# A Perceiver layer on one core: first tile started between two parts of the weight preparation, and both attentions in 32-wide matmuls

## The edit

Five things change together.

- Start: Wq, Wk, Wv and the first x and context are loaded first; each engine then runs the P and S1 items of tile 0 (`EARLY`), and only then the rest of the weight preparation (`rest`), before the loop.
- First attention: the weighted sum (PV) takes each head by itself, 32 weight columns (the head's queries) and 17 moving columns (16 values and a one), where one matmul had taken four heads and 65 columns and three VectorE operations had then masked out the wrong heads. C1 gathers by fp32 matmuls with parts of the identity. The fp16 residue of the probabilities moves from GpSimd to VectorE, and exp writes its fp32 result back to PSUM.
- Second attention: AT and AV work batch by batch in tiles of 32; mask and normalization run in two pieces in place of four. The clamp (max with 1e-12) moves from VectorE to GpSimd for half of the features, and into the copy out of PSUM, now on VectorE in place of ScalarE, for the other half.
- The scaling of the three layer norms moves from VectorE to ScalarE, with a shift made on GpSimd.
- Orders of all engines and the table of banks are new, with a pipeline of other depth (`AHEAD` 2 to 1, `BEHIND` 3 to 4); the DMA queue has an order of its own.

```diff
+EARLY = {
+    "pe": """
+        P1 P2 K.0 VB.0 A.0 ST.0 VB.1 K.1 K.2 A.1 PV.0 ST.1 K.3 VB.2 VB.3 A.2 ST.2 A.3 PV.1 ST.3 PV.2 PV.3
+    """,
...
-        def turns(engine, eng, run):
+        def turns(engine, eng, run, rest=None):
+
+            early = EARLY.get(engine, [])
+            for kind, args in early:
+                run(next(item for item in ORDERS[engine] if item[:2] == (kind, args)), Tile(None, 0))
+            if rest is not None:
+                rest()
...
@@ block.gpsimd @@
-                elif kind == "ST":
...
-                    g.tensor_tensor(ps[1][:, b % 2], pf[:, b % 2], ps[0][:, b % 2], ALU.subtract)\
-                     .then_inc(*pool_at["S1"].step("plo", b))
-                elif kind == "PV":
-                    b, = arg_
-                    pool.wait_ge(*act_at["S1"].after(t, "ohi", b))
-                    g.tensor_tensor(oms[1][:, b], om[:, b % 2], oms[0][:, b], ALU.subtract)\
-                     .then_inc(*pool_at["S1"].step("olo", b))
...
+                    if kind == "N":
+                        pool.wait_ge(*pool_at["S2"].after(t, "norm", c))
+                        pool.sem_inc(passed["pool"], 1)
+                        g.tensor_scalar(f, f, FEAT_EPS, None, ALU.max).then_inc(*pool_at["S2"].step("clamp", c))
@@ block.scalar @@
-                    s.activation(pf[:, b % 2].rearrange("p k n -> p (k n)"), bank("ST", b), ACT.Exp)\
+                    act.wait_ge(*act_at["S1"].after(t, "ph", b))
+                    s.activation(bank("ST", b), bank("ST", b), ACT.Exp)\
                      .then_inc(*act_at["S1"].step("pf", b))
@@ block.vector @@
-                    v.tensor_tensor(om[:, b % 2, 0:D].rearrange("p (j d) -> p j d", j=NQ), o4[:, :, 0:64],
-                                    mo.unsqueeze(1).to_broadcast([P, NQ, 64]), ALU.mult)\
-                     .then_inc(*dve_at["S1"].step("om", b))
...
+                    v.tensor_tensor(ps[1][:, b % 2].rearrange("p k n -> p (k n)"), bank("ST", b),
+                                    ps[0][:, b % 2].rearrange("p k n -> p (k n)"), ALU.subtract)\
+                     .then_inc(*dve_at["S1"].step("plo", b))
...
-                elif kind == "N":
-                    c, = arg_
...
-                    v.tensor_scalar(fl, fl, FEAT_EPS, None, ALU.max).then_inc(*at.step("clamp", c))
+                    v.tensor_scalar(featT[:, c, i].rearrange("p h n -> p (h n)"), bank("T", c, i), FEAT_EPS, None, ALU.max)\
+                     .then_inc(*dve_at["S2"].step("feat", c, i))
@@ block.tensor @@
                 elif kind == "PV":
...
                     for j in range(NQ):
-                        p = [[ps[n][:, b % 2, j % 2, m * 256 + j // 2 * P:m * 256 + (j // 2 + 1) * P] for n in range(2)]
-                             for m in range(2)]
-                        w = [[vs[n][:, b, m, j, :] for n in range(2)] for m in range(2)]
-                        last = split_product(out[:, j * 65:(j + 1) * 65],
-                                             [(p[m][0], p[m][1], w[m][0], w[m][1]) for m in range(2)])
+                        for m in range(2):
+                            for lo_p, lo_v in ((0, 0), (0, 1), (1, 0)):
+                                for h in range(4):
+                                    lo, cols = m * 256 + j // 2 * P + SQ * h, slice(h * (DK + 1), (h + 1) * (DK + 1))
+                                    last = mm(out[SQ * h:SQ * (h + 1), j * (DK + 1):(j + 1) * (DK + 1)],
+                                              ps[lo_p][:, b % 2, j % 2, lo:lo + SQ], vs[lo_v][:, b, m, j, cols],
+                                              m == lo_p == lo_v == 0, m == 1 and lo_p == 1)
...
-                    for b in range(BT):
-                        for n in range(2):
-                            last = mm(out[:, 0:D + 2 * H], collapse[:, b], oms[n][:, b], b == n == 0,
-                                      n == 1 and b == BT - 1)
+                    w = NQ * (DK + 2)
+                    for h in range(4):
+                        for b in range(BT):
+                            last = mm(out[SQ * b:SQ * (b + 1), h * w:(h + 1) * w], ident[:, SQ * h:SQ * (h + 1)],
+                                      om[:, b].rearrange("p j d -> p (j d)"), True, True)
...
-                    for h in range(4):
-                        last = mm(out[:, h * P:(h + 1) * P], featT[:, c + 1, i, h],
-                                  featT[:, c, i, h], True, True)
-                    last.then_inc(*pe_at["S2"].step("AT", g4))
+                    for h in range(8):
+                        for b in range(BT):
+                            rows_ = slice(SQ * b, SQ * (b + 1))
+                            last = mm(out[rows_, h * SQ:(h + 1) * SQ], featT[:, 2 * n + 1, h // 4, h % 4, rows_],
+                                      featT[:, 2 * n, h // 4, h % 4, rows_], True, True)
+                    last.then_inc(*pe_at["S2"].step("AT", n))
...
-                        last = mm(out[:, h * 96:(h + 1) * 96], at_m[:, g4 % 2, h], v1[:, lo:lo + 96], True, True)
-                    last.then_inc(*pe_at["S2"].step("AV", g4))
+                    for g in range(4):
+                        for b in (2 * p, 2 * p + 1):
+                            for c in range(4):
+                                rows_, h = slice(SQ * b, SQ * (b + 1)), 4 * g + c
+                                lo = b % 2 * 512 + g * AVW
+                                last = mm(out[SQ * c:SQ * (c + 1), lo:lo + AVW], at_m[rows_, h],
+                                          v1[rows_, h * (HD + 1):h * (HD + 1) + AVW], True, True)
```

More of the change, by code:

```diff
@@ L52 @@
 FEAT_EPS = 1e-12
+AVW = 68
 WSUM_EPS = 1e-8
@@ L85 @@
     "pool": {
[L86 to L89, removed]
+        "P0": ["rstd", "shift"], "P2": ["qlo"], "P3": ["bdlo"], "P4": ["xres"],
+        "CS": ["clo"], "C1": ["wv"], "C1e": ["sum"],
+        "L2a": ["rstd", "shift"], "N": ["norm", "clamp"], "M": ["norm"],
+        "3a": ["x2b"], "3x": ["rstd", "shift"], "3h": ["v", "w"], "3S": ["d"],
     },
@@ L117 @@
-    """,
-}
-AHEAD = 2
-BEHIND = 3
+        P0@1 C1 C1e 3a@-2 P2@1 CS.0@1 P3@1 L2a 3h.0@-2 CS.1@1 3h.1@-2 CS.2@1 3S.0@-2 3S.1@-2 CS.3@1 N.1
+        3x@-1 N.0 P4@1 M.3 M.2
+    """,
+    "sp": """
+        LX LC.2 LC.0 SO@-4 LC.1 LK LC.3
+    """,
+}
+AHEAD = 1
+BEHIND = 4
+EARLY = {
+    "pe": """
+        P1 P2 K.0 VB.0 A.0 ST.0 VB.1 K.1 K.2 A.1 PV.0 ST.1 K.3 VB.2 VB.3 A.2 ST.2 A.3 PV.1 ST.3 PV.2 PV.3
+    """,
+    "dve": """
+        P0 P1 P3 K.0 A.0 VB.0 ST.0 VB.1 K.1 A.1 K.2 ST.1 K.3 A.2 VB.3 VB.2 A.3 ST.2 ST.3
+    """,
+    "act": """
+        P0x P1 P2 CS.0 CS.1 K.0 CS.2 VB.0 ST.0 VB.1 CS.3 K.1 PV.0 K.2 ST.1 K.3 VB.2 VB.3 ST.2 ST.3 PV.1 PV.2
+        OS PV.3
+    """,
+    "pool": """
+        P0 P2 CS.0 P3 CS.1 CS.2 CS.3
+    """,
+}
@@ L168, in banks_of, with last_reader @@
     first = BANKS[".".join([kind, *(str(x) for x in args)])]
-    return range(first, first + (2 if kind in ("A", "ST") else 1))
+    return range(first, first + (2 if kind in ("A", "ST", "AV") else 1))
+def last_reader(kind, args):
+    if kind == "T" and args[0] >= 2:
+        return "dve", "feat"
+    return LAST_READER[kind]
 class Tile:
@@ L200, in __new__, with later @@
         return count
+def later(*counts):
+    return max(counts, key=lambda count: count.rank)
 class Progress:
@@ L253, in bass_perceiver_layer @@
         identb = sb("identb", [P, P], BF16)
-        collapse = sb("collapse", [P, BT, P], F16)
+        half = sb("half", [P, 1])
         mask4 = sb("mask4", [P, 4, SQ], F16)
@@ L258, in bass_perceiver_layer @@
         mask_c = sb("mask_c", [P, P])
-        half = sb("half", [P, 1])
+        causal = sb("causal", [P, SQ])
         bq4c = sb("bq4c", [P, KD])
@@ L384, in block_diagonal, with head_values, merged, reader @@
                                         mask4[:].unsqueeze(1).to_broadcast([P, 2 * BT, 4, SQ]), ALU.mult)
+        def head_values(n, b):
+            return vs[n][:, b].rearrange("p m j (h d) -> p (m j h) d", h=4)[:, :, 0:DK]
+        def merged():
+            return bank("C1")[:, 0:4 * NQ * (DK + 2)].rearrange("p (h j d) -> p j h d", h=4, j=NQ)
+        def reader(kind, args, t):
+            engine, step = last_reader(kind, args)
+            return at_of[engine][stage_of(kind)].after(t, step, *args)
         def bank_read(item, turn):
+            if turn.shifted(item[2]).first and item[:2] in EARLY["pe"]:
+                before = EARLY["pe"][:EARLY["pe"].index(item[:2])]
+                return [reader(*next(i for i in reversed(before) if n in banks_of(*i)), Tile(None, 0))
+                        for n in banks_of(*item[:2]) if any(n in banks_of(*i) for i in before)]
             order = ORDERS["pe"]
@@ L399, in bank_read @@
                         break
-            return [at_of[LAST_READER[kind][0]][stage_of(kind)].after(t, LAST_READER[kind][1], *args)
-                    for (kind, args), t in waits.items()]
+            return [reader(kind, args, t) for (kind, args), t in waits.items()]
```

(140 more changed lines are left out.)

421 lines of the change are left out of this document (197 added, 224 removed), and 4 rows, old and new, of the table STEPS.

## The computation

```python
x = x + xattn(layernorm(x), ctx)      # 16 heads of 16, softmax over 257 context rows
x = x + attn(layernorm(x))            # 16 heads of 64, causal linear attention over 32 rows:
#   q, k, v = heads(x @ Wq), heads(x @ Wk), heads(x @ Wv)
#   qf, kf  = max([softmax(K t), softmax(-K t)], 1e-12)        # 128 features a head
#   o = qf (cumsum kf v) / (qf cumsum kf);  y = o @ Wo
x = x + ffn(layernorm(x))             # route to 64 slots (top 8), GRU step on the slots, read back
```

## Where the time went without the edit

| what | value |
|---|---|
| time, median of 3 runs | 1932.15 us (1931.81 to 1933.93) |
| profiled execution: its own time; span | 1928.35 us; 1926.6 us |
| TensorE matmul busy, instructions | 1792.3 us (93%), 18918 |
| TensorE weight load busy | 1415.0 us (73%) |
| VectorE busy | 1646.9 us (85%) |
| ScalarE busy | 1372.6 us (71%) |
| GpSimd busy | 1180.0 us (61%) |
| chain that ended last | PE 66%, DVE 16%, issue 7%, ACT 7% |
| mean granted clock of TensorE | 0.976 |

### Profiler output for the unedited kernel

How to read it: one execution, slowest core, us unless ns; L and a number is a source line. 1 busy time by engine, 2 the same in 40 slices (tenths; PEclk the granted TensorE clock), 3 DMA queues, 4 the chain that set the end, 5 groups by cost and what they waited for, 6 DMA issues and landing times.

```text
span 1926.6 us, 59181 instructions
## 1 busy us (share of the span) xinstructions
PE 1792.3 (93%) x18918; PEld 1415.0 (73%) x18918; DVE 1646.9 (85%) x4066; ACT 1372.6 (71%) x4078; POOL 1180.0 (61%) x1019
## 2 busy tenths in 40 slices
PE   4688999999999999999999999999999999999975
PEld 3466777877777787777778777777877777788753
DVE  4478898899889889999988999988889998988963
ACT  2376777788777778787777888777778877777742
POOL 3465666667656666675656667665666766666622
PEclk8789999999999999999999999999999999999987
DMA  6011001110100101001011101101010010001000
GB/s 234 28 32 32 26 19 31 34 33 27 33 30 11 33 30 33 27 33 33 8 33 30 33 27 33 33 8 32 30 33 27 33 33 16 25 30 34 5 3 6
DMA packets 40601, 61.00 MB, mean 32 GB/s; under 512 B 8928, under 2 KB 18016, under 8 KB 40032
## 3 DMA queue, kind: packets, MB, share of 16 engines
q1 hardware_dynamic: 40544, 60.26, 10.0%
HBM read 55.78 MB, written 4.46 MB: 31 GB/s over the span
## 4 chain that ended last, share of the span: by engine, by line
PE 66%; DVE 16%; issue 7%; ACT 7%; SPq 1%; DVEq 1%; POOL 1%; DMA 1%; POOLq 0%; ACTq 0%
PE psum L1219 58%; PE psum L1409 4%; DVE nmax L1015 4%; ACT arg L801 3%; DVE arg L1084 2%; DVE fmx L1081 2%; DVE fsum L1090 2%; PE psum L1433 1%; PE psum L1286 1%; SPq L479 1%; DVE om L1034 1%; DVE ks_lo L999 1%; ACT pf L779 1%; ACT ps_hi L777 1%; DVE st L937 1%
## 5 line engine op out<-in xcount | busy, mean ns | idle before, releaser
L644 POOL TENSOR_TENSOR ps_lo<-pf,ps_hi 128x1024 f16<-128x1024 f32 x128 | 286.8, 2241 | 91.2 <-ACT pf L779 91.0
L665 POOL TENSOR_TENSOR arg<-arg,fsum 128x1024 f32<-128x1024 f32 x128 | 257.0, 2008 | 117.8 <-DVE fsum L1092 117.8
L801 ACT ACTIVATE arg<-psum,fmx 128x64 f32<-128x64 f32 x1024 | 315.3, 413 | 3.2 <-DVE arg L1084 3.2
L801 ACT ACTIVATION_READ_ACCUMULATOR arg<-psum,fmx 128x1 f32 x1024 | 278.9, 307 | 0.0
L635 POOL TENSOR_TENSOR cs_lo<-ctx_in,cs_hi 128x512 f16<-128x512 f32 x128 | 148.8, 1163 | 100.3 <-ACT cs_hi L749 100.3
L758 ACT ACTIVATE ks_hi<-psum,bkc 128x256 f16<-128x256 f32 x256 | 115.7, 538 | 120.1 <-PE psum L1219 120.1
L820 ACT COPY featT<-psum 128x512 f32<-128x512 f32 x256 | 150.3, 653 | 13.4 <-PE psum L1409 12.0
L1015 DVE TENSOR_REDUCE nmax<-psum 128x4 bf16<-128x1024 f32 x128 | 155.5, 1215 | 4.5 <-PE psum L1219 3.6
L1219 PE MATMUL psum<-featT 128*128 128x128 f32 x1024 | 144.7, 285 | 2.7 <-ACT featT L820 2.5
L777 ACT ACTIVATE ps_hi<-psum 128x1024 f16<-128x1024 f32 x128 | 140.6, 1098 | 8.1 <-PE psum L1219 7.0
L1219 PE MATMUL psum<-cs_hi,WK_hi 128*128 128x256 f16 x512 | 141.4, 276 | 2.2 <-POOL cs_lo L635 2.2
(11 more groups left out here) (276 smaller groups left out, 6425.5 us busy)
## 6 DMA issues: line engine op xcount, KB each, us to landing
ctx_in<-in_ctx SPq DMA_DIRECT2D x128, 256.0 KB, 3.1
kv_last<-kv_last_scratch SPq DMA_DIRECT2D x128, 64.0 KB, 1.9
x_in<-in_x SPq DMA_DIRECT2D x32, 128.0 KB, 2.1
out<-y_out SPq DMA_DIRECT2D x32, 128.0 KB, 1.7
arg<-in_aWq SPq DMA_DIRECT2D x1, 1024.0 KB, 4.9
featT<-in_aWk SPq DMA_DIRECT2D x1, 1024.0 KB, 7.0
ctx_in<-in_aWv SPq DMA_DIRECT2D x1, 1024.0 KB, 7.2
arg<-in_aWo SPq DMA_DIRECT2D x1, 1024.0 KB, 9.2
```

The costliest lines, as they stand in the source:

```text
L644: g.tensor_tensor(ps[1][:, b % 2], pf[:, b % 2], ps[0][:, b % 2], ALU.subtract)\
L665: g.tensor_tensor(f, f, fsum[:, c, 1].rearrange("p h s -> p (h s)").unsqueeze(2) .to_broadcast([P, 16, HD]), ALU.mult).then_inc(*pool_at[" ...
L801: last = s.activation(arg[:, c, h, 1], bank("F", c)[:, h * HD:(h + 1) * HD], ACT.Exp, bias=fmx[:, c, 1, h:h + 1], scale=-1.0, accum_out=fs ...
```

## On the chip

Slower: a run takes 19.1% more time than it did.

The kernel became slower: 2301.17 us (2294.22 to 2307.36) for 1931.98 us, a ratio of 1.191 (95% interval 1.187 to 1.195). The profiled execution's span is 2302.7 us for 1926.6 us.

The account below looks back on a forecast made before the run. The prediction took TensorE to bound the steady part, busy 52.53 of 54 us, so the cost of its small matmuls decides. Sum: 1932 - 74 - 16 - 20 = 1822 us, between 1720 and 1930.

Parts of the forecast that it names:

- the sum's first term: TensorE's weighted sum and second attention: four column pieces overlap, 2.3 us a tile less, 74 us in 32 tiles.
- The way to the other side that was named: Weighted-sum pieces on TensorE go one by one at 0.03 us: 8.6 us a tile more, 2187 us; slower given 0.20.
- Fewer waits: VectorE loses clamps and masking of the sums, gains the fp16 residue: 0.5 us a tile of fewer waits, 16 us.
- The early start: Before the loop, the first tile overlaps with weight preparation, where TensorE is busy 3.20 us of 20: 20 us less.

## Review

### Why the prediction was wrong

Forecast was 1822 us, faster; measured were 2301 us.

**Main cause: TensorE starved for instructions.** The change turns 591 pairs of weight load and matmul a tile into 1095. With 591 the loop is fetched once (0.56 MB in the whole run); with 1095 it is fetched again in every turn (5.16 MB). AT, AV and the weighted sum of the last batches stand close together, and their pieces go through the array faster than instructions arrive: in one stretch 31 to 35 ns a pair arrive, while four pieces of the weighted sum start in 0.03 us when nothing holds them up. So TensorE stops there for about 2 us after every 125 pairs or so, in the middle of equal matmuls. It also stops for 3.0 us at each of the loop's 25 returns to its start (75 us), ahead of a full-width matmul; that stop too is gone where the loop is fetched once. In all it is idle for 277 us that nothing in the profile releases. With the weighted sum alone put back in full-width matmuls, 807 pairs, 4.44 MB were fetched, 101 us of such idle time were left and the kernel took 2078 us. When all 32-wide matmuls were replaced by full-width ones, in the old number, which leaves part of the products out, 272 us of the idle time and 288 us of the time went (2013 us). When 504 small matmuls a tile whose result is not used restored the count there, the fetching came back (5.11 MB), with 137 us of such idle time, and the time was 2286 us; 151 us of it are those matmuls themselves.

**The step that failed** is the sum's first term: the weighted sum was priced at 45 ns for four pieces and the second attention at half its cost, 2.3 us a tile less, by the time that the array needs. The array kept to it. Four pieces of the weighted sum start every 0.03 us, so it costs what it did in full width. AT fell to 1.46 us from about 3.8 us (four groups, of 0.89 to 1.00 us from start to start); with AV, at most 2.5 us (1.58 and 0.95 us on either side of a stop), the second attention comes to 4.0 us where 3.8 were forecast. One such group of the kernel before, and what follows it:

```profile
1036.24 1.14 PE L1219 MATMUL psum<-featT 128*128 128x128 f32 x8
1037.22 0.33 PE L1219 MATMUL psum<-lg,same_b 128*128 128x64 f32 x2
```

The Trainium skill's page "TensorEngine Tiling (Array Packing)", section "Key Properties", says that different tiles can load and compute in parallel. The trace agrees for AT: its pieces of 32 moving columns start every 11 ns, where 32 columns would take some 13 ns at the 0.42 ns a column of full-width matmuls with 512 columns (0.21 to 0.22 us from start to start). For the weighted sum no run here tells overlap from pieces that are each a quarter as dear: a full-width pair with a single moving column takes 26 ns, and four of its pieces take 26 to 33 ns. What was taken for granted is that the next instruction is always there; its price was 8.7 us a tile of idle time (277 / 32).

**The way to the other side that was named**, pieces going one by one at 0.03 us, 8.6 us a tile and 2187 us in all, had nearly the right price for a wrong reason. While the stream runs, a piece starts every 7 to 11 ns; it is the supply of their instructions that goes at about 0.03 us a pair where they stand close. That the two prices agree is luck. The count could have been seen ahead: 18918 matmuls stood on the page before, and the new number can be counted in the diff, if every fp32 product is counted twice, as the trace shows it: 288 more in the weighted sum, 96 each in AT and AV, 24 in C1, 504 in all.

**Fewer waits, 0.5 us a tile, 16 us:** wrong in sign. VectorE did become 72 us less busy, but the idle time of TensorE that VectorE ended fell only from 86 to 77 us, and what ScalarE ended grew from 22 to 99 us (sums over the rows of what TensorE waited for). In the kernel with full-width matmuls only, 81 us over the kernel before remained, of which 64 us are more idle time of TensorE. The largest single wait there is new: 54 us for the second batch's keys, whose copy the new order puts behind a chunk's exponentials. With that copy moved ahead of them, the time fell by 13 us only, for the exponentials were waited for then (42 us). The rest goes with the granted clock, 0.936 for 0.976. Of these 81 us only the waits are shown; what among the orders and moved operations makes them was not settled.

**The early start, 20 us less:** it did not come. The first tile's first matmul starts at 15.6 us for 53.0, but its slot input is ready at 206.8 us for 202.2, and the end after the last tile's is 20.7 us for 20.9. Starving alone did not take the lead: with full-width matmuls only, the slot input is ready at 201.3 us. The lead is lost within the first tile's way through the stages; where was not looked into.

**The clock made it dearer:** in the stretch with the stops the granted clock was 0.71, a mix of 1.2 and 2.4 GHz, and it was 0.92 in the window behind it. This goes with TensorE being busy 44.5 us longer although AT and AV became cheaper. The key matmuls behind the stop where a turn begins took 302 ns on average for 276 before, and 275 again in the kernel with full-width matmuls only, which has no such stop. How much of the 44.5 us the stops account for was not measured, for that kernel too ran at a mean clock of 0.936.

### What to carry to other kernels

Before a matmul is cut into four that run side by side, count the instructions of the loop and how many of them follow closely: here a loop of 591 pairs stayed on the core and one of 807 was fetched again in each turn, and pieces of 7 to 11 ns then waited for instructions that came every 31 to 35 ns. Idle time of TensorE whose releaser is "issue", in the middle of equal matmuls or ahead of the first matmul of a turn, together with a risen volume on the instruction queue, is how the profile shows it. The same count costs less idle time where the pieces are slower: with full-width pairs of 26 ns each added to the kernel before, the stops were 42.5 us where the changed kernel had 277.1. That small pieces spread among long matmuls would pay is likely by this, but no run here was faster than the kernel before.

### What the runs showed of the hardware that was not expected

- A loop on TensorE with 591 pairs is fetched once, with 807 in each turn, with 16.4 KB packets; where the pieces stand close, a block of some 125 pairs came every 3.9 to 4.4 us, while the DMA engines were otherwise nearly still (share 0.02).
- In the three kernels with the changed order whose loop is fetched in each turn, TensorE also stood still at each of the 25 returns to the loop's start, for 2.8 to 3.2 us (75.3, 71.2 and 79.9 us in all with 1095, 807 and again 1095 pairs); in the two with that order whose loop is fetched once, it did not. With the old order, whose turns begin with a weighted sum, and dead full-width pairs, all stops together were 42.5 us.
- An fp32 matmul of the trace (half a product) with 128 weight columns costs about 109 ns with 32 moving columns (3.50 us for 32) and no more than some 125 ns with 128 (0.89 to 1.00 us for 8, start to start): the moving columns hardly count there. In 32-wide pieces one took 11 ns (1.46 us for 128), four of them 46 ns.
- Four fp16 pieces of 32 weight columns and 17 moving ones take the 0.03 us of one full-width matmul with 65 columns, no less: in the weighted sum the split bought nothing on TensorE, and paid 288 more pairs a tile.
